# A three-layer tower in parts of 256 samples, two matmuls a step inside the loop

### Which function is being tuned?

```python
xk = x0 = e                                  # (1024, 32, 16)
outs = []
for W in (W0, W1, W2):                       # (32, 32 or 64, 64)
    xk = relu(einsum('bmd,bhd,mhk->bkd', x0, xk, W))
    outs.append(sum(xk, axis=2))
h = concatenate(outs + [dense_ctx], axis=1)  # (1024, 208)
h = maximum(h @ W_top1 + b_top1, 0.0)        # 208 x 512
h = maximum(h @ W_top2 + b_top2, 0.0)        # 512 x 256
y = h @ W_top3                               # 256 x 1
```

### What was edited?

The tower is cut into parts of 256, 256, 256 and 128 samples, and the last 128 samples. From step 14 on, the fourth group of each step is preceded by two tower matmuls of 256 columns: four steps of layer one of a part, then four steps of layer two (the third part's layer two has all four groups of step 34). The part of 128 samples has its layer one in step 35 and its layer two in step 36. These all write the `turned` bank of PSUM, which the turning of the lookup's rows uses as well; `tower_out` is ScalarE's ReLU of a part, in the next step. `h1` and `h2` have SBUF of their own, and `ids_wide` moves into the fifth slot of `xb`. After the last step come the output matmuls of the first 896 samples and the whole tower of the last 128, whose layer-3 sums VectorE now makes in place of GpSimd.

```diff
-TOWER1_IN_STEP = {PAIRS + 1: {3: 0}, PAIRS + 2: {1: 1}, PAIRS + 3: {3: 2}, PAIRS + 4: {1: 3}}
-HALF = BATCH // 2
-H1_PAIR = 27
+PART = 2 * P128
+PARTS = [(0, PART), (PART, PART), (2 * PART, PART), (3 * PART, P128)]
+
+
+def tower_schedule():
+
+    plan = {}
+    for c in range(3):
+        first = 8 * c + 14
+        for m in range(M1):
+            plan[first + m, 3] = (1, c, m, 0, 2)
+        if c < 2:
+            for i in range(2 * M2):
+                plan[first + M1 + i, 3] = (2, c, i // 2, 2 * (i % 2), 2)
+        else:
+            for i in range(2 * M2):
+                plan[first + M1, i] = (2, c, i // 2, 2 * (i % 2), 2)
+    plan[PAIRS + 3, 1] = (1, 3, None, 0, 2)
+    plan[PAIRS + 4, 1] = (2, 3, None, 0, M1)
+    return plan
+
+
+TOWER = tower_schedule()
...
-        h1 = xb[:, H1_PAIR % SLOTS, :, :].rearrange("p (half m) n -> p half m n", half=2)
-        h2 = z1[:, :, 0:M2, :]
...
+        h1 = sb("h1", [P128, M1, PART])
+        h2 = sb("h2", [P128, M2, BATCH])
...
-        h1_ps = [[turned[:, :], acc1[:, :], turned[:, :], acc1[:, :]],
-                 [xk[1][:, 0, :], xk[1][:, 1, :], acc[0][:, :], acc[1][:, :]]]
-        h2_ps = [[xk[0][:, 0, :], xk[0][:, 1, :]], [turned[:, :], acc1[:, :]]]
-        y_ps = [xk[0][0:1, 0, :], xk[0][QUAD:QUAD + 1, 1, :]]
-
+        h1_last = [turned[:, 0:P128], xk[0][:, 0, 0:P128], xk[0][:, 1, 0:P128], xk[1][:, 0, 0:P128]]
+        h2_last = [xk[1][:, 1, 0:P128], acc1[:, 0:P128]]
+        y_early = [acc[1][0:1, 0:2 * PART], acc[1][QUAD:QUAD + 1, 0:PART + P128]]
+        y_last = acc[0][0:1, 0:P128]
...
+        def parts_ended(p, g):
+
+            return sum(1 for at, (layer, c, m, k0, ks) in TOWER.items()
+                       if at < (p, g) and (layer == 1 or k0 + ks == M1))
...
-                    if not isinstance(i, int) or 0 <= i < TILES:
+                    if 0 <= i < TILES and (n, i, jj) != (1, TILES - 1, PPT - 1):
...
+            def tower_out(p, g):
+
+                layer, c, m, k0, ks = TOWER[p, g]
+                if layer == 2 and k0 + ks < M1:
+                    return
+                first, width = PARTS[c]
+                act.wait_ge(part_done, parts_ended(p, g) + 1)
+                if layer == 1 and c == 0 and m == 0:
                     act.wait_ge(tower_loaded, 16 * 7)
-
-                    act.wait_ge(z_ready[1], GROUPS * (H1_PAIR + 1))
-                act.wait_ge(h1_done, M1 * half + m + 1)
-                nc.scalar.activation(h1[:, half, m, :], h1_ps[half][m], ACT.Relu, bias=bt1_sb[:, m:m + 1])\
-                    .then_inc(h1_ready, 1)
+                for i in range(M1 if layer == 1 else M2) if m is None else [m]:
+                    at = width * (i if m is None else i % 2)
+                    if layer == 1:
+                        last = nc.scalar.activation(h1[:, i, 0:width], turned[:, at:at + width], ACT.Relu,
+                                                    bias=bt1_sb[:, i:i + 1])
+                    else:
+                        last = nc.scalar.activation(h2[:, i, first:first + width], turned[:, at:at + width], ACT.Relu,
+                                                    bias=bt2_sb[:, i:i + 1])
+                last.then_inc(part_ready, 1)
...
+                for g in range(GROUPS):
+                    if (p - 1, g) in TOWER and p - 1 < PAIRS + 3:
+                        tower_out(p - 1, g)
...
+                if p >= PAIRS + 3 and (p, 1) in TOWER:
+                    tower_out(p, 1)
...
+            for m in range(M1):
+                act.wait_ge(h1_done, m + 1)
+                nc.scalar.activation(h1[:, m, 0:P128], h1_last[m], ACT.Relu, bias=bt1_sb[:, m:m + 1]).then_inc(h1_ready, 1)
+            for m in range(M2):
+                act.wait_ge(h2_done, m + 1)
+                nc.scalar.activation(h2[:, m, BATCH - P128:], h2_last[m], ACT.Relu, bias=bt2_sb[:, m:m + 1])\
+                    .then_inc(h2_ready, 1)
+            act.wait_ge(y_done, 3)
+            nc.scalar.activation(y_sb[:, BATCH - P128:], y_last, ACT.Copy).then_inc(y_ready, 1)
...
+            done = SUMS * (TILES - 1) + PPT - 2
+            dve.wait_ge(r_ready[2], PAIRS)
+            dve.wait_ge(summed[1], done)
+            nc.vector.tensor_tensor(zacc[1][:, :], zacc[1][:, :], r3[:, PPT - 1, :], ALU.add).then_inc(summed[1], 1)
+            dve.wait_ge(summed[1], done + 1)
+            nc.vector.tensor_tensor(zacc[1][:, 0:CHUNK], zacc[1][:, 0:CHUNK], zacc[1][:, CHUNK:COLS], ALU.add)\
+                .then_inc(summed[1], 1)
+            dve.wait_ge(summed[1], done + 2)
+            nc.vector.tensor_tensor(zsum[1][0:HID, bass.ts(TILES - 1, P128)], zacc[1][:, 0:P128], zacc[1][:, P128:CHUNK],
+                                    ALU.add).then_inc(summed[1], 1)
             dve.wait_ge(y_done, 2)
-            nc.vector.tensor_copy(y_sb[:, HALF:BATCH], y_ps[1]).then_inc(y_ready, 1)
+            nc.vector.tensor_copy(y_sb[:, 0:2 * PART], y_early[0]).then_inc(y_ready, 1)
+            nc.vector.tensor_copy(y_sb[:, 2 * PART:BATCH - P128], y_early[1]).then_inc(y_ready, 1)
...
+            def tower(p, g):
+
+                layer, c, m, k0, ks = TOWER[p, g]
+                first, width = PARTS[c]
+                cols = slice(first, first + width)
+                if layer == 1 and not m:
+                    for n in range(2):
+                        pe.wait_ge(summed[n], SUMS * (first + width) // P128)
+                    if c == 0:
                         pe.wait_ge(tower_loaded, 16 * 7)
-
-                    for n in range(2):
-                        pe.wait_ge(summed[n], SUMS * (TILES // 2) * (half + 1))
-                if half == 0:
-
-                    if m == 0:
-                        pe.wait_ge(lines_ready, TILES)
-                    elif m == 1:
-                        pe.wait_ge(r_ready[0], PAIRS)
-                    else:
-                        pe.wait_ge(h1_ready, m - 1)
-                elif m == 0:
-
-                    pe.wait_ge(z_ready[1], GROUPS * PAIRS)
-                    pe.wait_ge(r_ready[2], PAIRS)
-                cols = slice(HALF * half, HALF * (half + 1))
-                ms = slice(P128 * m, P128 * (m + 1))
-                nc.tensor.matmul(h1_ps[half][m], wt1_sb[:, 0, ms], zsum[0][:, cols], start=True, stop=False)
-                nc.tensor.matmul(h1_ps[half][m], wt1_sb[0:HID + DIM, 1, ms], zsum[1][:, cols], start=False, stop=True)\
-                    .then_inc(h1_done, 1)
-
-            def tower2(half):
-
-                if half == 0:
-
-                    pe.wait_ge(z_ready[0], GROUPS * PAIRS)
-                for m in range(M2):
-                    for k in range(M1):
-                        pe.wait_ge(h1_ready, M1 * half + k + 1)
-                        last = nc.tensor.matmul(h2_ps[half][m], wt2_sb[:, k, P128 * m:P128 * (m + 1)],
-                                                h1[:, half, k, :], start=k == 0, stop=k == M1 - 1)
-                    last.then_inc(h2_done, 1)
+                same_step = sum(1 for at in range(g) if (p, at) in TOWER and at % 2 == 1)
+                wait(pe, part_ready, parts_ended(p, g) - same_step)
+                wait(pe, lines_ready, min(p // PPT, TILES - 1) + 1)
+                for i in range(M1 if layer == 1 else M2) if m is None else [m]:
+                    out = turned[:, width * (i if m is None else i % 2):][:, 0:width]
+                    ms = slice(P128 * i, P128 * (i + 1))
+                    for k in range(k0, k0 + ks):
+                        if layer == 2:
+                            last = nc.tensor.matmul(out, wt2_sb[:, k, ms], h1[:, k, 0:width], start=k == 0,
+                                                    stop=k == M1 - 1)
+                        else:
+                            rows_k = P128 if k == 0 else HID + DIM
+                            last = nc.tensor.matmul(out, wt1_sb[0:rows_k, k, ms], zsum[k][0:rows_k, cols],
+                                                    start=k == 0, stop=k == 1)
+                if layer == 1 or k0 + ks == M1:
+                    last.then_inc(part_done, 1)
...
+                    if (p, g) in TOWER:
+                        tower(p, g)
                     if in_range(p - 3) and in_range(p - 5):
                         both_layers(p, j % 2, g)
                     elif in_range(p - 3):
                         one_layer(0, p - 3, j % 2, g)
                     elif in_range(p - 5):
                         one_layer(1, p - 5, j % 2, g)
-                    if g in tower1_parts(p):
-                        tower1(0, tower1_parts(p)[g])
...
-            tower2(0)
+            pe.wait_ge(part_ready, parts_ended(PAIRS + 5, 0))
+            wait(pe, r_ready[2], PAIRS - 1)
+            for n, (out, cols) in enumerate(zip(y_early, (slice(0, 2 * PART), slice(2 * PART, BATCH - P128)))):
+                for k in range(M2):
+                    last = nc.tensor.matmul(out, wt3_sb[:, k:k + 1], h2[:, k, cols], start=k == 0, stop=k == M2 - 1)
+                last.then_inc(y_done, 1)
```

(120 more changed lines are left out.)

### Where does the old version spend its time?

How to read it: one execution, slowest core, us unless ns; L and a number is a source line. 1 busy time by engine, 2 the same in 40 slices (tenths; PEclk the granted TensorE clock), 3 DMA queues, 4 the chain that set the end, 5 groups by cost and what they waited for, 6 DMA issues and landing times.

```text
span 644.5 us, 8575 instructions
## 1 busy us (share of the span) xinstructions
PE 599.4 (93%) x3110; PEld 257.8 (40%) x3110; DVE 588.0 (91%) x289; ACT 330.0 (51%) x579; POOL 439.9 (68%) x354
## 2 busy tenths in 40 slices
PE   7878988899999899999999999999999999999998
PEld 6745333333333343343333333433333333333443
DVE  5579999799999999999999999999999999999820
ACT  0326544566655454566665555555566665552512
POOL 6778878888888878888888888867880834020310
PEclk9989999899999999999999999999999999999999
DMA  8687594247443744366443833384445643000000
GB/s 301 159 288 265 106 341 140 93 113 278 142 141 82 237 120 122 131 203 192 152 135 89 287 110 130 96 232 136 152 132 162 225 144 134 1 1 1 2 1 0
DMA packets 49197, 93.05 MB, mean 144 GB/s; under 512 B 12881, under 2 KB 35873, under 8 KB 40834
## 3 DMA queue, kind: packets, MB, share of 16 engines
q1 hardware_dynamic: 39554, 89.60, 41.9%
q0 software_dynamic: 7584, 1.96, 3.2%
q10 hardware_dynamic: 2016, 0.93, 0.6%
HBM read 82.75 MB, written 9.70 MB: 143 GB/s over the span
## 4 chain that ended last, share of the span: by engine, by line
DVE 57%; PE 14%; issue 10%; POOL 9%; DMA 5%; SPq 3%; ACT 1%; ACTq 1%; DVEq 0%; POOLq 0%
DVE z L680 55%; PE acc_l L808 6%; POOL rows L407 4%; POOL z L462 4%; DMA wheel<-lines 2%; DMA x<-wheel 2%; PE acc_l L819 1%; PE acc_l L793 1%; DMA xb<-pack 1%; PE xk L771 1%; SPq L333 1%; SPq L289 1%; DVE rows L654 1%; POOL zacc L422 1%; ACTq L289 1%
## 5 line engine op out<-in xcount | busy, mean ns | idle before, releaser
L680 DVE TENSOR_TENSOR z<-xb,xk 128x2048 f32<-128x2048 f32 x256 | 564.1, 2277 | 19.0 <-PE acc_l L808 9.9
L808 PE MATMUL acc_l<-z,w_sb 128*64 128x512 f32 x1920 | 438.7, 598 | 24.6 <-DVE z L680 24.5
L407 POOL DMA_INDIRECT rows<-tbl,ids_sb x224 | 215.4, 962 | 68.5 <-issue 67.3
L808 PEld LDWEIGHTS acc_l<-z,w_sb 128*64 128x64 f32 x1920 | 149.8, 137 | 268.8 <-issue 267.8
L462 POOL TENSOR_TENSOR z<-x,xb 128x2048 f32<-128x2048 f32 x29 | 132.4, 4566 | 44.8 <-DMA xb<-wheel 44.4
L527 ACT ACTIVATE xk<-r 32x512 f32<-32x512 f32 x256 | 151.6, 592 | 15.3 <-DVE z L680 11.5
L509 ACT ACTIVATE r<-acc_l 64x256 f32<-64x256 f32 x72 | 27.2, 378 | 185.5 <-PE acc_l L793 182.1
L793 PE MATMUL acc_l<-z,w_sb 128*64 128x256 f32 (+1 forms) x640 | 87.9, 386 | 7.7 <-POOL z L462 4.8
L523 ACT ACTIVATE xk<-r 64x512 f32<-64x512 f32 x128 | 76.2, 596 | 6.1 <-DVE z L680 3.6
L793 PEld LDWEIGHTS acc_l<-z,w_sb 128*64 128x64 f32 (+1 forms) x640 | 49.0, 136 | 68.5 <-issue 58.5
L422 POOL TENSOR_TENSOR zacc<-zacc,r 128x512 f32<-128x512 f32 (+1 forms) x32 | 40.8, 1275 | 45.9 <-ACT r L513 31.0
(11 more groups left out here) (60 smaller groups left out, 126.1 us busy)
## 6 DMA issues: line engine op xcount, KB each, us to landing
xb<-wheel SPq DMA_DIRECT2D x64, 1024.0 KB, 5.7
x<-wheel SPq DMA_DIRECT2D x124, 64.0 KB
rows<-tbl,ids_sb POOLq DMA_INDIRECT x237
wheel<-lines SPq DMA_DIRECT2D x12, 160.0 KB
wheel<-lines SPq DMA_DIRECT2D x7, 256.0 KB
wheel<-lines SPq DMA_DIRECT2D x7, 192.0 KB
wheel<-lines SPq DMA_DIRECT2D x6, 224.0 KB
xb<-pack SPq DMA_DIRECT2D x1, 1152.0 KB, 10.0
```

The lines of the kernel that those rows point to most:

```text
L407: pool.indirect_dma_start(out=rows[:, tile % 2, n, :], out_offset=None, in_=tables[n], in_offset=bass.IndirectOffsetOnAxis(ap=ids_sb[:, n: ...
L680: nc.vector.tensor_tensor(z[:, n, g % 2, :, :], xb[:, s, v0:v0 + GROUP, :], xk[n][:, u, :].unsqueeze(1).broadcast_to([P128, GROUP, COLS]), ...
L808: last = nc.tensor.matmul(acc[bank][HID * n:HID * (n + 1), :], weights[n][:, k, :], z[:, n, g % 2, v, :], start=k == 0, stop=k == 2 * MT - 1)
```

### What were the times without the change?

| what | before |
|---|---|
| time, median of 3 | 645.42 us (645.41 to 646.85) |
| profiled execution: time, span | 646.36 us, 644.5 us |
| TensorE busy | 599.4 us (93%) |
| VectorE busy | 588.0 us (91%) |
| ScalarE busy | 330.0 us (51%) |
| GpSimd busy | 439.9 us (68%) |
| VectorE products (L680) | 256 of 2277 ns |
| chain that ended last | VectorE 57%, TensorE 14%, issue 10%, GpSimd 9% |
| VectorE idle before its last copy (L730) | 25.3 us |
| issue of the output's store, end of span | 642.91 us, 644.5 us |

### What happened to the run time?

New time over old: 0.9825, so faster.

The changed kernel takes 634.25 us (median of 4 runs, 633.76 to 636.76) where the kernel before took 646.02 us beside it: a ratio of 0.9825, 95% interval 0.981 to 0.9841, so 11.8 us less. Run again later it took 635.15 us (ratio 0.9827, 0.9801 to 0.9854). The profiled execution was the longest of the first four, 636.76 us, and its span is 635.0 us against 644.5 us before, 9.6 us less. Each execution's mean granted clock of TensorE is on record as well: 0.992 in the profiled one, 1.000, 1.000 and 0.997 in the others (634.31, 634.2 and 633.76 us).

What follows compares the result with a forecast made beforehand. VectorE was taken to set the pace from the 300th microsecond, with TensorE becoming the limit by a little after the change. 645.4 - 16.5 + 5.5 + 1.5 - 2 = 633.9 us, predicted as 634 us, range 628.5 to 640.

Steps and rivals of the forecast that it cites:

- the price in the loop: In 21 steps, two 256-column matmuls cost 0.26 us each step above TensorE's free time, 5.5 us added in all.
- the 2 us to come back: Steps 33 and 34: the 512-column parts go, where VectorE lost 2.2 us, so 2 us are regained.
- the wait at step 34: Start of step 34: TensorE waits for both ScalarE ReLUs of step 33 and the tower's own, 1.5 us added.
- The end gets 16.5 us shorter: After the last layer-3 matmuls: a new tail of about 8.5 us replaces 25.0 us, saving 16.5 us.
- The price of the pair: In the loop: a half-width pair of tower matmuls takes TensorE some 1.05 us with the switch of shapes.
- The free time: In the loop: TensorE's wait for products, 11.3 us in 260 us, leaves about 0.79 us a step.
- The sum: Whole kernel: 645.4 - 16.5 + 5.5 + 1.5 - 2 = 633.9 us.
- The other side: In the loop: all 21 steps pay the whole 1.05 us, 22 us, ending at 650 us; chance of slower 0.04.

### Why was the prediction right, and where its steps were not?

The forecast was 634 us, and 634.25 was measured. The main cause of the result: most of the tower now runs on TensorE inside steps in which it used to wait for VectorE. With the first three parts moved out of the loop to behind the last step and all else as changed, the kernel took 653.5 us, 19.2 us more. Two steps of the sum failed, the price in the loop, which was too high, and the 2 us to come back, which didn't; the wait at step 34 was too small.

- **The end gets 16.5 us shorter**, as only 128 samples of the tower stay there. Right: from the end of the last layer-3 matmuls 25.0 us before, 8.4 us after, 16.6 us less. The matmul price taken from the old end (0.22 us for 128 columns) held.
- **Each of 21 steps pays 0.26 us above what TensorE has free, 5.5 us in all.** This step failed. VectorE's 152 products from step 15 to step 34, 19 steps, took 334.17 us before and 335.27 after, so 1.1 us, and with the tower's matmuls left out of steps 14 to 33 again 334.17. The price of the pair was right (1.06 us from its first pass to the next group, forecast 1.05). The free time was read too small: 0.79 us a step was the sum of TensorE's waits for products that the trace shows, divided by the steps, and the step was taken for 18.2 us from the products' own length of 2.277 us, though they overlap and follow each other every 2.2 us, 17.6 us a step. In the changed kernel a step of TensorE without any wait takes 512.66 - 495.24 = 17.42 us with the pair, so 16.4 without: 1.2 us were free. Of this a plain step before shows 0.74 + 0.16 us as waits (the mean of 0.79 also holds the steps that turn rows, which have less), and the rest doesn't show as a wait. TensorE's timeline before, and then after:

```profile
493.34 1.06 PE L793 MATMUL acc_l<-z,w_sb 128*64 128x256 f32 x8
494.28 3.65 PE L808 MATMUL acc_l<-z,w_sb 128*64 128x512 f32 x16
...
503.07 3.65 PE L808 MATMUL acc_l<-z,w_sb 128*64 128x512 f32 x16 [0.16 <-DVE z L680]
507.47 3.65 PE L808 MATMUL acc_l<-z,w_sb 128*64 128x512 f32 x16 [0.74 <-DVE z L680]
```

```profile
495.24 1.03 PE L819 MATMUL acc_l<-z,w_sb 128*64 128x256 f32 x8
496.10 3.60 PE L834 MATMUL acc_l<-z,w_sb 128*64 128x512 f32 x16
...
508.12 1.13 PE L792 MATMUL turned<-h,wt_sb 128*128 128x256 f32 x4
509.18 3.65 PE L834 MATMUL acc_l<-z,w_sb 128*64 128x512 f32 x16
512.66 1.03 PE L819 MATMUL acc_l<-z,w_sb 128*64 128x256 f32 x8
```

The same four layer-1 matmuls (eight passes) are followed by the next group after 0.94 us before and after 0.86 us now; we read the 0.08 us as waiting that the modelled end of the matmul covers. Steps that turn rows need 0.6 us more than 17.42, and the three plain ones beside each nearly make up for it. With the tower's matmuls doubled a plain step took 18.29 us and the kernel 649.4 us, so the room is now used up.

- **TensorE waits 1.5 us for ScalarE's ReLUs at the start of step 34.** Right as a mechanism, too small in size. The wait was 1.99 us, and behind it TensorE's granted clock fell to the lower level in both profiles of the changed kernel, which cost 1.6 to 1.7 us more. With the tower's ReLU done ahead of the two large ones the stretch from step 13 to the end was 3.7 us shorter, and the kernel took 631.9 us. Part of the 3.7 us hangs on the execution: in three of the changed kernel's nine the mean granted clock was 1.000, so the fall didn't come, and against these the kernel with the early ReLU was 1.8 to 3.1 us faster at the same clock. With small matmuls filling the wait its one profile was 1.9 us shorter from step 13 to the end and had no fall. The Trainium skill, "TensorE: Matmul & The Clock Gate", section "What's actually happening", says that full rate is not the default and that activity is what releases the throttle. The profiles agree with it: in the first the granted clock was 1.00 ahead of the idle of 1.99 us and 0.53 and 0.57 behind it. The executions without a fall show that this idle alone doesn't settle it.
- **The tower's 512-column parts leave steps 33 and 34, and 2 us come back.** This failed too: 0.9 us came back up to the end of VectorE's 157th product, and steps 35 and 36 took it away again. From the first of the 152 products to the end of the last layer-3 matmuls the kernel before took 367.2 us, and with the first three parts of the tower moved behind the last step it was 367.2 us again, with only the 128-sample part left, in steps 35 and 36. In the changed kernel the part of this stretch behind the 152 products grew from 33.05 to 38.60 us, by 5.5 us. Of these the wait and the clock at step 34 are 3.7, and the other 1.9 are the four matmul pairs in step 34, to which the prediction gave no price beyond 0.26 us for one of them: its groups start 4.64 us apart, against 4.4 us for two products of VectorE.
- **The sum.** Forecast for the steps +5.5 + 1.5 - 2 = +5 us; the trace has +1.1 + 5.5, and 0.4 us ahead of them, +7 us. So the profiled execution gained 9.6 us. The medians gained 11.8 and, the second time, 10.6 us. One reason for the difference is the clock: the profiled execution of the changed kernel had a mean granted clock of 0.992, the one before 0.995, and the executions of the changed kernel at 1.000 were 1.3 to 2.9 us faster than its profiled ones. The total was right partly by luck: an overestimate in the loop and an underestimate around step 34 cancelled.
- **The other side** (every step pays its whole 1.05 us, 650 us) is not what happened: without the loop's matmuls the kernel was 2.1 us faster, not 20.

### What carries over to other kernels?

Free time of a nearly full engine is not the sum of the waits shown: take the period of the limiting engine's chain from starts, 17.6 us here and not 8 x 2.277, and subtract the engine's work from a stretch in which it never waits. What is filled into such room should be tried at twice its size as well: here the first matmul pair cost 0.06 us a step and the second at least 0.64 (18.29 us a step with both, 17.65 with one). Where a pipeline changes its rhythm (here the last full step), look at what each in-order engine does first: a 0.47 us ReLU behind two others cost 3.7 us in the profile, and 1.8 to 3.1 us in executions without a fall of the clock. And where a cost may hang on the clock, compare executions by their granted clock before calling it the kernel's.

### What did the runs show of the hardware that was not expected?

An idle of TensorE of 1.99 us, between stretches in which it was busy without a gap, was followed by the lower clock in three profiles of three: two of the changed kernel and one with the tower's matmuls in the loop doubled (sixteen 512-column passes in 4.49, 5.35 and 5.33 us instead of 3.65). The fall began at once in one and 1.1 to 1.4 us behind the end of the idle in the other two. It doesn't come in every execution: the mean granted clock was 1.000 in three of nine executions of the changed kernel, and in four of ten with the doubled matmuls. So two single profiles in which it didn't come show less than they seem to: one behind an idle of 1.96 us, with about 5% of TensorE's time free in the steps ahead, and one with eight identity matmuls (2.05 us of work with no use) in the idle. Whether the free time or the filling kept the clock up is open.
